# A macaron transformer block on eight cores: the load of the up weights moves from SyncE's queue to ScalarE's

## The chip, the cores and the metric

The kernel runs on the 8 cores of one Trainium2 chip. Each core computes one of eight sequences and shares nothing with the others. The time is that of the slowest core, in device microseconds (us). Five engines work side by side in a core: TensorE (PE; its weight loads are listed as PEld), VectorE (DVE), ScalarE (ACT), GpSimd (POOL) and SyncE (SP), which only issues transfers. Sixteen DMA engines carry out the transfers that SyncE and ScalarE issue.

## What is computed

```python
# x: (8, 512, 128) float32, one sequence of 512 rows per core
x = x + 0.5 * ffn(layernorm(x), w_gate, w_up, w_down)           # front
x = x + attention(layernorm(x), Wq, bq, Wk, bk, Wv, bv, ln_g, ln_b, Wo, bo)
x = x + 0.5 * ffn(layernorm(x), w_gate, w_up, w_down)           # back

def ffn(x, w_gate, w_up, w_down):     # weights int32, 384 hidden units, scaled by 1/127
    gate = x @ (w_gate.T / 127); up = x @ (w_up.T / 127)
    return (silu(gate) * up) @ (w_down.T / 127)
# attention: 16 query heads in 4 groups, 4 key and value heads of 8, causal,
# softmax, an inner layernorm with ln_g and ln_b, then the projection Wo, bo
```

## The kernel before

A core holds its 512 rows as four tiles of 128 rows (tile 0 to 3), and everything stays in SBUF from the first load to the last store. Each engine has a program of its own, written out by hand as a list of steps: `PE_ORDER`, `SCALAR_ORDER`, `VECTOR_ORDER` and `POOL_ORDER` (lines 47 to 99). A step waits on the semaphores of the steps whose results it reads, and an engine never takes a later step of its list ahead of an earlier one.

The loads are issued at the start. SyncE issues ten of them one after the other (lines 286 to 295): tile 0 of the rows, tiles 2 and 3 together (called x2 here), the gate weights `wg`, the up weights `wu`, the down weights `wd`, `wq`, `small`, `wkv`, `bias` and `wo`. ScalarE issues one, tile 1 of the rows (line 511, called x1 here), and then loads its table of functions (line 512). Each of the three weight tensors of the feed-forward part is 128 x 384 int32, 192 KB. Each load has a semaphore that counts 16 when it has landed.

The front feed-forward part of tile i goes as follows. VectorE takes the statistics (`stats`, line 644, then `aggr`), GpSimd raises the variance to the power of -0.5 (`power`), VectorE normalises (`norm`, line 654), and TensorE transposes (`turn`, line 345). ScalarE copies the result as the float16 `high` part (line 532), and VectorE makes the float16 rest `low` (line 659). TensorE multiplies with the gate weights (`gate`: 6 matmuls) and with the up weights (`up`: 6 matmuls), both through the helper on line 313. ScalarE applies silu (line 541), VectorE multiplies by up (`hmul`, line 677), TensorE multiplies with the down weights (`down`), and VectorE adds the residual.

The integer weights become float16 on ScalarE: `gate_weights` (line 516) and `up_weights` (line 520), each waiting for its load. The parts of the lists that matter here are these:

```
PE      ... turn.ln1.0 (warm) turn.ln1.1 (8 warm) gate.front.0 turn.ln1.2 gate.front.1 up.front.0 up.front.1 ...
ScalarE high.ln1.0 gate_weights.0 high.ln1.1 up_weights.0 high.ln1.2 silu.front.0 silu.front.1 down_weights.0 ...
VectorE ... stats.ln1.2 norm.ln1.1 aggr.ln1.2 low.ln1.0 stats.ln1.3 norm.ln1.2 ...
```

The `warm` steps are matmuls on zeros that fill TensorE's time until the first real ones. `stats.ln1.2` is the first step that waits for x2; `norm.ln1.1` and `low.ln1.0` stand behind it in VectorE's list. `gate.front.0` waits for `low.ln1.0` and `gate_weights.0`, `up.front.0` for `up_weights.0`.

Of the kernel before, what the change touches and what calls it, by code (L numbers as in the profile page):

```python
# [191 lines left out]
def macaron(nc, x, wg, wu, wd, wq, small, bias, wkv, wo, out):  # L192
    with ExitStack() as ctx:
        def sb(name, shape, dt=F32):
            return ctx.enter_context(nc.sbuf_tensor(name, [P] + shape, dt))
# [8 lines left out]
        wg_i, wu_i, wd_i = (sb(n, [HIDDEN], I32) for n in ("wg_i", "wu_i", "wd_i"))  # L204
# [56 lines left out]
        def mix_sums(i):  # L261
# [3 lines left out]
        landed = {n: ctx.enter_context(nc.semaphore(f"{n}_landed")) for n in  # L265
                  ("x0", "x1", "x2", "wg", "wu", "wd", "wq", "small", "bias", "wkv", "wo")}
# [4 lines left out]
        def after(*step):  # L271

            return done[step[0]], NTH[step]
# [10 lines left out]
        @block.sync  # L284
        def _(sp):
            sp.dma_start(x_rows[:, 0, :], x[0:P, :]).then_inc(landed["x0"], 16)  # L286
            sp.dma_start(x_rows[:, 2:4, :], x[2 * P:4 * P, :].rearrange("(i p) d -> p i d", p=P)).then_inc(landed["x2"], 16)
            sp.dma_start(wg_i[:, :], wg).then_inc(landed["wg"], 16)
            sp.dma_start(wu_i[:, :], wu).then_inc(landed["wu"], 16)
            sp.dma_start(wd_i[:, :], wd).then_inc(landed["wd"], 16)  # L290
            sp.dma_start(wq_f[:, :], wq).then_inc(landed["wq"], 16)
            sp.dma_start(small_s[:, :], small).then_inc(landed["small"], 16)
            sp.dma_start(wkv_f[:, :, :], wkv).then_inc(landed["wkv"], 16)
            sp.dma_start(bias_f[0:BIAS_ROWS, :], bias).then_inc(landed["bias"], 16)
            sp.dma_start(wo_f[:, :], wo).then_inc(landed["wo"], 16)
            for i in [s[2] for s in VECTOR if s[:2] == ("residual", "back")]:
                sp.wait_ge(*after("residual", "back", i))
                sp.dma_start(out[P * i:P * i + P, :], y[:, i, :]).then_inc(stored, 16)
            sp.wait_ge(stored, 16 * TILES)

        @block.tensor
        def _(pe):
# [17 lines left out]
            def bias_(_):  # L320

                pe.wait_ge(*load_of("wo"))
                pe.wait_ge(*load_of("small"))
                pe.wait_ge(*load_of("bias"))
                pe.wait_ge(ones_set, 1)
                ps = begin("bias", 0)
                part(ps[:, 0:D], par("ln_b").to_broadcast([P, P]), wo_f[:, :], start=True)
                return part(ps[:, 0:D], ones[0:1, :], bias_f[0:1, 2 * P:3 * P])

            def wo_mean(_):  # L330

                pe.wait_ge(*after("wo_g", 0))
                pe.wait_ge(*after("mean", 0))
                return part(begin("wo_mean", 0)[:, 0:D], mean_of[:, :], wo_g[:, :], start=True)
# [174 lines left out]
        def _(act):  # L509
            activate, copy = nc.scalar.activation, nc.scalar.copy  # L510
            act.dma_start(x_rows[:, 1, :], x[P:2 * P, :]).then_inc(landed["x1"], 16)
            nc.scalar.preload_act_table_set("silu_and_others")

            def gate_weights(_):
                act.wait_ge(*load_of("wg"))
                return activate(wg_s[:, :], wg_i[:, :], ACT.Copy, scale=WSCALE)
# [80 lines left out]
        def _(dve):  # L597
# [10 lines left out]
            def mean(_):  # L608
                return v.memset(mean_of[:, :], 1.0 / D)
# [283 lines left out]
```

## Time and profile before

| what | value |
|---|---|
| time, median of 3 runs | 60.64 us (60.56 to 61.14) |
| the profiled execution, its own time | 60.79 us |
| its span, slowest core, first to last instruction | 59.0 us (cores: 58.6 to 59.0) |
| around the span | 1.79 us |
| TensorE busy, slowest core | 53.6 us, 91% |
| VectorE, ScalarE, GpSimd busy | 45.6, 39.8, 23.2 us |
| granted TensorE clock, all cores | 1.000 |
| moved by DMA | 1.50 MB |

Starts in the rows are counted in us from the start of the core's span. The time to landing of a load is counted from the start of its issue. A row in brackets such as [0.66 <-DMA wu_i<-wu] says that the engine was idle for 0.66 us ahead of the instruction and what ended that.

### The profile page before, as it was taken

The page shows a single profiled execution, that of the slowest core. Times are in us where ns is not written, and L with a number is a line of the kernel's source. Part 1 is how long each engine was busy: PE and PEld are TensorE (multiplying, and loading weights), DVE is VectorE, ACT ScalarE, POOL GpSimd, SP SyncE. Part 2 cuts the span into 40 slices and gives each one's busy share as a digit, 9 for nine tenths or more (in the row PEclk, how much of TensorE's full clock was granted, in tenths as well). Part 3 has the DMA queues.
Part 4 walks back from the last instruction along what each step waited for, and adds up shares of the span by engine and source line. Part 5 has one row for each costly group of instructions (what it writes and reads, how often), then busy time and mean ns, then how long its engine had stood idle before and what let it go on. Part 6 is the DMA issues. An engine that isn't in the chain of part 4 may idle for free.

```text
span 59.0 us, 2248 instructions; the slowest of 8 cores (58.6 to 59.0 us)
## 1 busy us (share of the span) xinstructions
PE 53.6 (91%) x827; PEld 40.8 (69%) x827; DVE 45.6 (77%) x132; ACT 39.8 (67%) x84; POOL 23.2 (39%) x57
## 2 busy tenths in 40 slices
PE   1996999999999999998999999999999999969940
PEld 1995689979876676673646675774667967857930
DVE  3464759999496988997998969999974618999730
ACT  1601496149985789699999696779999944536700
POOL 1842899266985596810470000003326600330000
PEclk9999999999999999999999999999999999999999
DMA  0868810000000000000000000000000000000132
GB/s 0 155 70 241 222 54 0 0 0 17 0 0 6 11 0 0 6 0 0 11 0 0 0 11 0 0 0 11 0 0 0 11 0 0 0 11 0 40 94 50
DMA packets 2219, 1.50 MB, mean 26 GB/s; under 512 B 496, under 2 KB 2208, under 8 KB 2208
## 3 DMA queue, kind: packets, MB, share of 16 engines
q1 hardware_dynamic: 2064, 1.29, 9.8%
q8 instruction: 7, 0.11, 0.8%
q10 hardware_dynamic: 144, 0.07, 0.4%
q14 instruction: 4, 0.03, 0.3%
HBM read 1.09 MB, written 0.26 MB: 23 GB/s over the span
## 4 chain that ended last, share of the span: by engine, by line
PE 71%; DVE 8%; DMA 7%; POOL 5%; issue 3%; SPq 1%; ACT 1%; POOLq 0%; DVEq 0%
PE banks L313 65%; DMA x_rows<-x 7%; PE banks L345 4%; PE banks L495 2%; DVE back_hu L677 2%; POOL x_mid L836 1%; DVE back_h L666 1%; DVE ln_xn L654 1%; DVE triples L644 1%; POOL k_diag L829 1%; POOL k_less L802 1%; POOL k_rows L806 1%; SPq L286 1%; ACT q_full L555 1%; DVE x_att L727 1%
## 5 line engine op out<-in xcount | busy, mean ns | idle before, releaser
L581 ACT ACTIVATE probs<-banks 128x1024 f32<-128x1024 f32 (+1 forms) x20 | 18.1, 939 | 2.4 <-PE banks L313 2.3
L702 DVE TENSOR_REDUCE m_part<-banks 128x4 f16<-128x1024 f32 (+7 forms) x16 | 15.3, 986 | 1.7 <-PE banks L313 1.4
L313 PE MATMUL banks<-probs,v_diag 128*32 128x128 f32 x288 | 9.7, 276 | 0.0
L812 POOL TENSOR_TENSOR ln_rstd<-ln_mv,neg_half 128x1 f32<-128x1 f32 x12 | 6.8, 569 | 6.1 <-DVE ln_mv L649 6.1
L313 PEld LDWEIGHTS banks<-probs,v_diag 128*32 128x32 f32 x288 | 7.3, 109 | 1.8 <-issue 1.5
L812 POOL TENSOR_TENSOR inner_rstd<-inner_mv,neg_half 128x1 f32<-128x1 f32 x4 | 2.2, 555 | 15.6 <-DVE inner_mv L649 15.6
L313 PE MATMUL banks<-k_diag,q_rows 64*128 64x512 f16 (+7 forms) x48 | 7.5, 318 | 0.3
L313 PE MATMUL banks<-q_shifted,k_diag 64*128 64x256 f16 x72 | 7.1, 272 | 0.1
L702 DVE TENSOR_REDUCE m_stat<-banks 128x4 f16<-128x256 f32 (+7 forms) x8 | 5.8, 750 | 0.2 <-PE banks L313 0.2
L313 PE MATMUL banks<-warm_zeros 128*128 128x128 f16 x45 | 4.7, 291 | 1.2 <-DVE warm_zeros L599 1.2
L532 ACT CAST ln_high<-banks 128x128 f16<-128x128 f32 x8 | 2.0, 265 | 5.1 <-PE banks L345 5.1
L313 PEld LDWEIGHTS banks<-warm_zeros 128*128 128x128 f16 x45 | 4.4, 141 | 1.3 <-DVE warm_zeros L599 1.2
L313 PEld LDWEIGHTS banks<-k_diag,q_rows 64*128 64x128 f16 x48 | 2.6, 93 | 2.8 <-issue 1.6
L313 PEld LDWEIGHTS banks<-q_shifted,k_diag 64*128 64x128 f16 x72 | 2.8, 94 | 2.4 <-issue 1.6
L313 PE MATMUL banks<-ln_high,wg_s 128*128 128x128 f16 x24 | 4.0, 220 | 0.1
L313 PE MATMUL banks<-wd_s,back_hu 128*128 128x128 f32 x24 | 3.5, 289 | 0.6 <-DVE back_hu L677 0.5
L313 PE MATMUL banks<-ln_low,wg_s 128*128 128x128 f16 x24 | 4.0, 219 | 0.0
L313 PE MATMUL banks<-ln_high,wu_s 128*128 128x128 f16 x24 | 3.7, 219 | 0.1
L659 DVE TENSOR_TENSOR ln_low<-banks,ln_high 128x128 f16<-128x128 f32 x8 | 2.1, 268 | 2.2 <-ACT ln_high L532 2.2
L313 PE MATMUL banks<-ln_low,wu_s 128*128 128x128 f16 x24 | 3.7, 219 | 0.0
L345 PE MATMUL banks<-ident,ln_xn 128*128 128x128 f32 x12 | 3.2, 294 | 0.6 <-DVE ln_xn L654 0.6
L313 PEld LDWEIGHTS banks<-wd_s,back_hu 128*128 128x128 f32 x24 | 3.0, 191 | 1.0 <-DVE back_hu L677 1.0
(117 smaller groups left out, 122.4 us busy)
## 6 DMA issues: line engine op xcount, KB each, us to landing
out<-y SPq DMA_DIRECT2D x4, 64.0 KB, 1.6
wg_i<-wg SPq DMA_DIRECT2D x1, 192.0 KB, 4.2
wu_i<-wu SPq DMA_DIRECT2D x1, 192.0 KB, 5.1
wd_i<-wd SPq DMA_DIRECT2D x1, 192.0 KB, 5.1
x_rows<-x SPq DMA_DIRECT2D x1, 128.0 KB, 4.1
bias_f<-bias SPq DMA_DIRECT2D x1, 72.0 KB, 3.9
x_rows<-x ACTq DMA_DIRECT2D x1, 64.0 KB, 2.5
x_rows<-x SPq DMA_DIRECT2D x1, 64.0 KB, 2.3
```

Of the source, the lines that this page charges most:

```text
L286: sp.dma_start(x_rows[:, 0, :], x[0:P, :]).then_inc(landed["x0"], 16)
L313: return mm(ps, w, x, start=start, stop=True, skip_group_check=True)
L345: return nc.tensor.transpose(begin("turn", name, i)[:, 0:P], rows, ident[:, :])
L495: last = nc.tensor.transpose(ps[:, x, :, :, :], mixed[:, i, x, :], ident[:, :])
L532: return copy(high[name][:, i, :], bank("turn", name, i)[:, 0:P])
L555: return activate(q_full[:, i, :] if i in ON_POOL else q_parts[:, i, 0, :], bank("q", i)[:, 0:P], ACT.Identity, bias=bq_s[:, :])
L581: return activate(probs[w][:, e, :, 0:n, :].rearrange("p a n c -> p a (n c)"), banks("logits", w, e)[:, :, 0:2 * ROWS * n], ACT.Exp)
L644: return v.bn_stats(ln[name]["bn"][:, i, 0:6], source[name](i))
L659: return v.tensor_tensor(low[name][:, i, :], bank("turn", name, i)[:, 0:P], high[name][:, i, :], ALU.subtract)
L677: return v.tensor_tensor(F["hu"][:, i, part], F["h"][:, i, part], ups, ALU.mult)
L702: return v.tensor_reduce(o, banks("scores", t, c)[:, :, 0:WIDE * (z - a)].rearrange("p a (u b k) -> p a b u k", b=IN_PAIR, k=KB), AX.XY, A ...
L812: return g_.tensor_tensor(ln[name]["rstd"][:, i:i + 1], ln[name]["mv"][:, i, 1:2], neg_half[:, :], ALU.pow)
```

## The change

The load of the up weights is taken out of SyncE's list, where it was the fourth, and is issued by ScalarE directly behind the load of tile 1 and ahead of the table of functions. Its size, destination and semaphore stay the same. The six loads that followed it on SyncE each move up by one place.

```diff
             sp.dma_start(x_rows[:, 0, :], x[0:P, :]).then_inc(landed["x0"], 16)
             sp.dma_start(x_rows[:, 2:4, :], x[2 * P:4 * P, :].rearrange("(i p) d -> p i d", p=P)).then_inc(landed["x2"], 16)
             sp.dma_start(wg_i[:, :], wg).then_inc(landed["wg"], 16)
-            sp.dma_start(wu_i[:, :], wu).then_inc(landed["wu"], 16)
             sp.dma_start(wd_i[:, :], wd).then_inc(landed["wd"], 16)
...
             act.dma_start(x_rows[:, 1, :], x[P:2 * P, :]).then_inc(landed["x1"], 16)
+            act.dma_start(wu_i[:, :], wu).then_inc(landed["wu"], 16)
             nc.scalar.preload_act_table_set("silu_and_others")
```

## Rows read from the trace of the kernel before

**Rows 1.** Spans of four of the eight cores.

```profile
core 0: 59.0 us, clock 1.000
...
core 3: 58.6 us, clock 1.000
...
core 6: 59.0 us, clock 1.000
core 7: 58.8 us, clock 1.000
```

**Rows 2.** Chain that ended last, core 0: start, us, what.

```profile
7.72 0.23 issue
```

**Rows 3.** Timeline of ScalarE, core 0: start, us, engine, line, operation.

```profile
0.79 0.40 ACTq L511 DMA_DIRECT2D x_rows<-x  x1
1.22 1.28 ACT L512 ACT_TABLE_LOAD   x1 [1.22 <-PEq L887]
5.83 0.27 ACT L532 CAST ln_high<-banks 128x128 f16<-128x128 f32 x1 [3.33 <-PE banks L345]
6.00 0.53 ACT L516 ACTIVATE wg_s<-wg_i 128x384 f16<-128x384 int32 x1
...
7.33 0.52 ACT L520 ACTIVATE wu_s<-wu_i 128x384 f16<-128x384 int32 x1 [0.66 <-DMA wu_i<-wu]
...
8.66 0.54 ACT L524 ACTIVATE wd_s<-wd_i 128x384 f32<-128x384 int32 x1
```

**Rows 4.** Timeline of TensorE, core 0: first up matmul.

```profile
7.96 0.22 PE L313 MATMUL banks<-ln_high,wu_s 128*128 128x128 f16 x1 [0.23 <-issue]
```

**Rows 5.** Timeline of TensorE, core 3: first up matmul.

```profile
7.53 0.22 PE L313 MATMUL banks<-ln_high,wu_s 128*128 128x128 f16 x1 [0.19 <-issue]
```

**Rows 6.** Timeline of TensorE, core 6: first gate matmul and first up matmul.

```profile
6.62 0.22 PE L313 MATMUL banks<-ln_high,wg_s 128*128 128x128 f16 x1
...
7.99 0.22 PE L313 MATMUL banks<-ln_high,wu_s 128*128 128x128 f16 x1
```

**Rows 7.** Timeline of ScalarE, core 7: the two weight conversions.

```profile
6.21 0.52 ACT L516 ACTIVATE wg_s<-wg_i 128x384 f16<-128x384 int32 x1 [0.54 <-DMA wg_i<-wg]
...
6.79 0.53 ACT L520 ACTIVATE wu_s<-wu_i 128x384 f16<-128x384 int32 x1
```

**Rows 8.** Timeline of TensorE, core 7: first gate matmul and first up matmul.

```profile
6.88 0.22 PE L313 MATMUL banks<-ln_high,wg_s 128*128 128x128 f16 x1 [0.95 <-ACT wg_s L516]
...
7.66 0.22 PE L313 MATMUL banks<-ln_high,wu_s 128*128 128x128 f16 x1
```

**Rows 9.** Timeline of SyncE, core 0: issues.

```profile
1.23 0.42 SPq L287 DMA_DIRECT2D x_rows<-x  x1
1.70 0.46 SPq L288 DMA_DIRECT2D wg_i<-wg  x1
2.20 0.43 SPq L289 DMA_DIRECT2D wu_i<-wu  x1
```

**Rows 10.** DMA issues by line, core 0: size, us from issue to landing.

```profile
wg_i<-wg SPq DMA_DIRECT2D x1, 192.0 KB, 4.1
wu_i<-wu SPq DMA_DIRECT2D x1, 192.0 KB, 5.1
...
x_rows<-x ACTq DMA_DIRECT2D x1, 64.0 KB, 3.0
```

**Rows 11.** Timeline of ScalarE, core 6: the two weight conversions.

```profile
5.95 0.52 ACT L516 ACTIVATE wg_s<-wg_i 128x384 f16<-128x384 int32 x1 [0.31 <-DMA wg_i<-wg]
...
7.36 0.52 ACT L520 ACTIVATE wu_s<-wu_i 128x384 f16<-128x384 int32 x1 [0.74 <-DMA wu_i<-wu]
```

**Rows 12.** Stretches, core 0: busy of each engine, clock, DMA share, GB/s.

```profile
5.25:7.25 2.00, 2.00 (x20) 1.63 (x19) 1.58 (x8) 0.85 (x3) 1.44 (x5) 1.00 1.02 259
```

**Rows 13.** Stretches, core 6, same columns.

```profile
3.75:4.50 0.75, 0.75 (x10) 0.75 (x8) 0.43 (x3) 0.00 (x0) 0.75 (x2) 1.00 0.12 18
```

**Rows 14.** Timeline of VectorE, core 6: statistics of tile 2.

```profile
5.39 0.29 DVE L644 BATCH_NORM_STATS2 triples<-x_rows 128x6 f32<-128x128 f32 x1 [0.76 <-DMA x_rows<-x]
```

## The prediction

> **What bounds the kernel now.** Begin with the page: TensorE is busy for 91% of the span and its clock is granted in full, so a delay at the start is not won back unless something later has slack. The spans of the cores [rows 1] say whether it has. Set against them the start of the first up matmul, the first instruction that needs the moved load. Core 0: 7.96, span 59.0, difference 51.04 us [rows 1, 4]. Core 3: 7.53 and 58.6, 51.07 [rows 1, 5]. Core 6: 7.99 and 59.0, 51.01 [rows 1, 6]. Core 7: 7.66 and 58.8, 51.14 [rows 1, 8]. The start differs by 0.46 us between these cores, the rest by 0.13. So the remainder is a constant of about 51.05 us, and what moves the first up matmul moves the end, one for one. The metric is the slowest core: the latest such start, now 7.99.
>
> Now ask in each core what set that start. In core 0 the chain of waits has a gap at 7.72, just ahead of the first up matmul [rows 2]; ScalarE's timeline tells why: `up_weights` started at 7.33 after 0.66 us of idleness that the up load ended [rows 3]. From conversion to first up matmul it took 7.96 - 7.33 = 0.63 us. Core 7 is the other kind. There ScalarE waited 0.54 us for the gate load and converted at 6.21, so that load landed at 6.2 [rows 7]; TensorE waited 0.95 us for that and began the gate matmuls at 6.88 [rows 8]. `up_weights` followed at 6.79 with no wait [rows 7], and the up matmuls began at 7.66. So there are two routes to the same start:
> - up route: landing of the up load + 0.66 (2.20 + 5.1 = 7.3 to 7.96 in core 0 [rows 4, 9, 10]);
> - gate route: landing of the gate load + 1.46 (6.2 to 7.66 in core 7 [rows 7, 8]). Twelve gate matmuls and a transpose stand ahead of the up matmuls in the list, hence the 0.8 more.
>
> The gate load is therefore the more valuable by 0.8 us: it may be that much earlier and still bind as tightly. In core 0 it lands at 1.70 + 4.1 = 5.8 and the up load at 2.20 + 5.1 = 7.3 [rows 9, 10]; in core 6 ScalarE was idle until either load landed, and converted at 5.95 and 7.36 [rows 11]. The gate route would allow 7.26 and 7.36 there; the up route binds by 0.7 and 0.6.
>
> **The change, part by part.** *ScalarE's issue.* One issue more, some 0.40 to 0.46 us by the neighbouring ones [rows 3, 9], placed at about 1.2. It pushes the table load from 1.22 to about 1.7, and its end from 2.50 to 3.0. Behind it ScalarE is idle to 5.83 [rows 3], so it costs nothing; were that 3.33 us of cover gone, it would cost its 0.45.
>
> *SyncE's queue.* The down weights and the five loads behind them are issued 2.68 - 2.20 = 0.48 us sooner by the spacing of the issues (0.47 to 0.50 [rows 9]). Their first user on ScalarE, the down conversion at 8.66, had no idle time ahead of it [rows 3], so an earlier landing brings nothing. The four stores are untouched. Zero.
>
> *The up load itself.* It is issued at 1.2 in place of 2.20, so a full microsecond sooner, and 0.5 ahead of the gate load at 1.70. Its own wait should shrink, since it only has to land before ScalarE comes to it. This side of the account is worth at most the difference of the routes, 0.6 to 0.7 us in cores 0 and 6. But core 7 gains nothing from it (its gate route binds), so the slowest core would go from 7.99 to at best 7.66: a gain of 0.33 us, no more.
>
> *The gate load.* This is the other side. The same 192 KB that travelled behind the gate load now travels ahead of or beside it. In the bulk of the loading the engines are full: DMA share 1.02 at 259 GB/s between 5.25 and 7.25 in core 0 [rows 12]. One 192 KB load, 196.6 thousand bytes, takes 0.76 us at that rate. The up load's pieces are in line before the gate load's, because they are issued earlier and have only tile 1 ahead of them, while the gate load has tiles 0, 2 and 3. If the two queues are served in turn, the gate load's last piece on each DMA engine comes after the up load's last. Lower end of this cost: the gate load is later by the 0.76 us. Core 7's lands at 6.2 + 0.76 = 6.96 and its up matmuls start at 8.42; with 51.14 behind them its span is 59.5 to 59.6. Upper end: the gate load lands when the up load landed before, as the bytes ahead of it are then the same, 7.3 in cores 0 and 6. Start 8.8, span 59.8. These bounds are +0.5 and +0.8 against 59.0.
>
> Against this stands a stretch in which the engines stand nearly still: 18 GB/s and share 0.12 from 3.75 to 4.50 in core 6 [rows 13]. It is 0.75 us long, at 259 GB/s room for the whole load. If a second queue can move bytes there, the delay of the gate load falls towards zero. The trace of before does not show what holds the engines there, so the cost of the gate load runs from 0 to 0.8 us. I take +0.5 on the end: nearer to the full-rate end, since ScalarE's queue already runs beside SyncE's before that stretch and nothing in the rows says that it keeps running in it. I leave 0.2 off for what may move in the gap.
>
> The Trainium skill, "DMA: Bandwidth & Descriptors", section "Issuing engines are not separate DMA queues", says that transfers from different issuing engines interleave on the same 16 DMA engines and that spreading them only saves issue time. By it the gap would be of no use to the second queue, and the sum would be the upper end, +0.8. Tile 1's load, the one on ScalarE's queue, took 3.0 us [rows 10], which neither confirms nor contradicts it.
>
> *x2.* Tiles 2 and 3 now share the engines with the up load too. `stats.ln1.2` waited 0.76 us for them in core 6 and began at 5.39 [rows 14]; the gate matmuls began 1.23 later, at 6.62 [rows 6], with `low.ln1.0` behind it in VectorE's list. A delay of the full 0.76 there gives 7.38, against 6.96 + 0.68 = 7.64 by the gate load (landing to first gate matmul 0.68 in core 7 [rows 7, 8]). Hidden behind the later gate load; if that isn't late, this becomes the limit.
>
> **The sum.** Span 59.0 + 0.5 = 59.5; with 1.79 around it 61.3 for a profiled execution of 60.79; the median of the runs lies 0.15 below that one, so 61.1 us.
>
> **The rivals.** *The gap is used* (the other side). The up load travels in the still stretch and the gate load keeps its time: 60.64 - 0.33 = 60.3. For it: the second queue holds only two loads, and the stretch is long enough. Against it: x2 and the gate load are themselves held in it. It decides for a gain when the slowest core's gate load lands before 7.99 - 1.46 = 6.5, that is when it is delayed by less than 0.3 us in core 7 and 0.6 in core 6. The Trainium skill, "Perfetto Trace Analysis", section "DMA Optimizations", recommends spreading transfers over engines where descriptor generation is the bottleneck; SyncE's issues at 0.48 us per 192 KB would allow some 400 GB/s, above the 259 of [rows 12], so the trace does not say that it is.
>
> *Half and half.* The delay is about 0.3 to 0.6 and eats what the earlier up load gives: between 60.6 and 60.9.
>
> *A second stall.* The tail of x2 or the gate load meets the still stretch twice, as its last pieces wait behind pieces of the up load that are held. That adds the stretch's 0.75 us to the lower end of +0.5: 61.9.
>
> *The change doesn't do what it says.* If issues from both queues are worked off in one line, the up load stands there ahead of the gate load anyway, and the forecast's upper end holds, 61.4.
>
> **How the numbers follow.** Gate load pushed back (61.1 to 61.4): 0.52. Half and half: 0.23. Gap used: 0.16. Second stall: 0.09. A measurement of this kernel tells about 1%, 0.6 us, from no change. Over 1% slower is above 61.25: less than half of the first case and all of the last, 0.31. Over 1% faster is below 60.03, beyond the 0.33 us that core 7 allows; only an earlier end of the still stretch in all cores gives it, 0.04. Within 1%: 0.65. The range takes in the gap used below and reaches towards the second stall: 60.2 to 61.7.
>
> **What would show it.** Right: ScalarE's idle time before `up_weights` is gone, the one before `gate_weights` has grown to about 1 us, the gate load takes 4.8 to 5.5 us to land in the slow cores, TensorE's wait ahead of the first gate matmul is that of core 7 or longer, and first up matmul to end is still 51.0 to 51.2. Wrong: the gate load's time to landing is unchanged, or VectorE's wait for x2 takes over, or the time after the first up matmul is no longer constant.

## The result and the profile after

The change makes the kernel slower. After it, the median of six runs is 62.89 us (62.47 to 63.22); the kernel before, on the same chip in the same comparison, takes 60.83 us (60.56 to 61.14, six runs). The ratio is 1.033 with an interval of 1.0288 to 1.0372, so 2.06 us or 3.3% are lost where 0.5 us were forecast. The time lies outside the predicted range of 60.2 to 61.7. Medians here are over all runs and ratios over the fast ones alone, as any kernel has executions in a slower state.

The profiled execution of the changed kernel took 62.47 us. The spans of five of its cores, answering to [rows 1]:

```profile
core 0: 60.7 us, clock 1.000
core 1: 60.0 us, clock 1.000
core 2: 59.3 us, clock 1.000
...
core 5: 60.7 us, clock 1.000
core 6: 60.0 us, clock 1.000
```

Before, the eight cores lay between 58.6 and 59.0. Now they fall into three kinds: cores 2, 3 and 4 at 59.3 to 59.5, cores 1 and 6 at 60.0, cores 0, 5 and 7 at 60.5 to 60.7. Each kind shows another cause of delay. In the code for TensorE the line numbers are one lower than before (312 for 313, 344 for 345).

**First kind: the loads.** ScalarE, core 2, columns as in [rows 3], then the first step of VectorE that needs x2, as in [rows 14]:

```profile
1.23 0.46 ACTq L511 DMA_DIRECT2D wu_i<-wu  x1
1.72 1.28 ACT L512 ACT_TABLE_LOAD   x1 [1.72 <-PEq L887]
...
6.49 0.52 ACT L516 ACTIVATE wg_s<-wg_i 128x384 f16<-128x384 int32 x1 [1.00 <-DMA wg_i<-wg]
...
7.07 0.53 ACT L520 ACTIVATE wu_s<-wu_i 128x384 f16<-128x384 int32 x1
```

```profile
5.93 0.29 DVE L644 BATCH_NORM_STATS2 triples<-x_rows 128x6 f32<-128x128 f32 x1 [1.25 <-DMA x_rows<-x]
```

The idle time ahead of `up_weights` is gone and the one ahead of `gate_weights` is 1.00 us. Over all cores the gate conversion starts between 6.26 and 6.92, against 5.57 to 6.21 before. The load that moved most is x2: from its issue to its landing it takes 4.4 to 4.8 us, where it took 2.2 to 4.1 before, 1.05 more on the mean of the eight cores; the gate load takes 0.8 more. VectorE begins with x2 at 5.69 to 6.06, against 4.46 to 5.39 before. Times to landing in core 0, columns as in [rows 10]:

```profile
wu_i<-wu ACTq DMA_DIRECT2D x1, 192.0 KB, 4.7
wg_i<-wg SPq DMA_DIRECT2D x1, 192.0 KB, 5.2
...
x_rows<-x SPq DMA_DIRECT2D x1, 128.0 KB, 4.6
```

The gate load takes 5.2 us in place of 4.1 [rows 10]. TensorE in core 2 shows what that does:

```profile
5.03 0.22 PE L312 MATMUL banks<-warm_zeros 128*128 128x128 f16 x1
6.53 0.33 PE L344 MATMUL banks<-ident,ln_xn 128*128 128x128 f32 x1 [1.28 <-DVE ln_xn L654]
...
7.16 0.22 PE L312 MATMUL banks<-ln_high,wg_s 128*128 128x128 f16 x1
7.22 0.22 PE L312 MATMUL banks<-ln_low,wg_s 128*128 128x128 f16 x1
...
8.26 0.22 PE L312 MATMUL banks<-ln_high,wu_s 128*128 128x128 f16 x1
```

The first up matmul is at 8.26, the span 59.3, the difference 51.04: the constant of the prediction. Cores 3 and 4 give 51.0 and 51.1. But note the second line: TensorE stands idle for 1.28 us ahead of the transpose of tile 1, because `norm.ln1.1` stands behind `stats.ln1.2` in VectorE's list and that waits for x2.

**Second kind: VectorE is held.** In cores 1 and 6 the first up matmul is no later (8.14 and 8.23), yet 51.9 and 51.8 us follow it. VectorE in core 1, then GpSimd in core 1:

```profile
8.52 1.62 DVE L654 TENSOR_SCALAR ln_xn<-x_rows,ln_mv,ln_rstd 128x128 f32<-128x128 f32 x1
8.89 1.25 DVE L677 TENSOR_TENSOR front_hu<-front_h,banks 128x384 f32<-128x384 f32 x1
```

```profile
8.34 0.30 POOL L760 TENSOR_SCALAR_AFFINE_SELECT mask_s<-warm_zeros 64x128 bf16<-64x128 f16 x1
8.60 0.28 POOL L772 CAST pair_rows<-small_s 128x128 f16<-128x128 f32 x1
8.84 0.33 POOL L789 COPY wv_s<-wkv_f 128x16 f32<-128x16 f32 x2
9.11 0.94 POOL L749 MEMSET m_stat<- 128x1024 f32 x1
```

`norm.ln1.3` takes 1.62 us and ends at 10.14, some 0.1 us behind the end of GpSimd's memset at 10.05; the multiplication behind it ends at the same time. In all five cores in which this step takes over 1 us (0, 1, 5, 6 and 7) it ends 0.08 to 0.10 us behind the end of that memset. In core 2 the same step takes 0.35 us:

```profile
8.65 0.35 DVE L654 TENSOR_SCALAR ln_xn<-x_rows,ln_mv,ln_rstd 128x128 f32<-128x128 f32 x1
8.91 0.55 DVE L677 TENSOR_TENSOR front_hu<-front_h,banks 128x384 f32<-128x384 f32 x1
```

The Trainium skill, "SBUF — State Buffer", section "SBUF: two separate sides", says that VectorE and GpSimd share one pair of ports as an exclusive lock, where the loser is blocked and not slowed. The ends at 10.05 and 10.14 agree with a block. Here it runs on across GpSimd's instructions from 8.60 to 10.05, and why core 2's step slipped past the same train of copies isn't shown by the rows.

**Third kind: TensorE at 1.2 GHz.** TensorE in core 5:

```profile
5.38 0.31 PE L312 MATMUL banks<-warm_zeros 128*128 128x128 f16 x1
6.38 0.48 PE L344 MATMUL banks<-ident,ln_xn 128*128 128x128 f32 x1 [0.68 <-DVE ln_xn L654]
6.65 0.95 PE L312 MATMUL banks<-warm_zeros 128*128 128x128 f16 x7
...
7.39 0.31 PE L312 MATMUL banks<-ln_high,wg_s 128*128 128x128 f16 x1
7.50 0.31 PE L312 MATMUL banks<-ln_low,wg_s 128*128 128x128 f16 x1
...
8.89 0.31 PE L312 MATMUL banks<-ln_high,wu_s 128*128 128x128 f16 x1
...
10.49 0.24 PE L312 MATMUL banks<-ln_low,wg_s 128*128 128x128 f16 x1
10.56 0.22 PE L312 MATMUL banks<-ln_high,wg_s 128*128 128x128 f16 x1
```

For comparison TensorE in core 1, its first gate matmul and first up matmul:

```profile
7.36 0.22 PE L312 MATMUL banks<-ln_high,wg_s 128*128 128x128 f16 x1 [0.35 <-ACT wg_s L516]
...
8.14 0.22 PE L312 MATMUL banks<-ln_high,wu_s 128*128 128x128 f16 x1
```

Read the distance of neighbouring starts. In core 2 it is 0.055 to 0.06 us for 128 columns, the level of 2.4 GHz; here it is 0.107, about twice as much, the level of 1.2 GHz. So it goes from the first gate matmul to 10.49. The first up matmul comes 1.50 us behind the first gate matmul where core 1 needs 8.14 - 7.36 = 0.78, a loss of 0.72. Behind it stand (10.49 - 8.89) / 0.107 = 15 more slow matmuls at 0.05 each, 0.78. This second part is the whole of why 51.81 us follow the first up matmul in place of 51.05. The held `norm.ln1.3`, which this core has too (1.23 us), adds nothing to it: experiment 2 takes the hold away, and its cores at this level still have 51.3 to 51.6 us behind that matmul, as much as their 5 to 10 slow matmuls explain.

The low level shows in two forms. In core 5 the granted clock reads 1.000 all the same, and the first lines above show that it didn't fall in the idle time: the warm matmul ahead of that was slow already (0.31 us, in core 2 it took 0.22), and so were the seven behind it (0.95 us in all). TensorE had not yet come up to 2.4 GHz when it fell idle, and it then came up only at 10.5; in cores 0 and 7 likewise, at 10.0 to 10.2. In the other form TensorE has been at 2.4 GHz and the granted clock falls; experiment 3 shows that one. It is the form of the other executions: in five of the six runs of the changed kernel a core has a mean granted clock of 0.972, and it is the slowest one, with 61.0 to 61.4 us of span. Of the 24 runs of the kernel before that stand beside the experiments below, three have a core at such a clock or lower.

### The profile page after: what moved, and what is told of

It is laid out like the page before. It is cut to its first block, busy times and chain, and to the rows that moved or that the text cites. A ratio compares the mean times of both kernels' runs of the same rounds, so it can differ in the third digit from the quotient of the medians.

```text
span 60.7 us, 2248 instructions; the slowest of 8 cores (59.3 to 60.7 us)
## 1 busy us (share of the span) xinstructions
PE 55.3 (91%) x827; PEld 42.7 (70%) x827; DVE 46.2 (76%) x132; ACT 40.0 (66%) x84; POOL 23.1 (38%) x57
## 4 chain that ended last, share of the span: by engine, by line
PE 71%; DVE 8%; DMA 7%; POOL 5%; issue 3%; ACT 1%; SPq 1%; POOLq 0%; DVEq 0%
PE banks L312 65%; DMA x_rows<-x 7%; PE banks L344 4%; PE banks L494 2%; DVE back_hu L677 2%; POOL x_mid L836 1%; DVE back_h L666 1%; DVE ln_xn L654 1%; DVE triples L644 1%; POOL k_diag L829 1%; POOL k_less L802 1%; POOL k_rows L806 1%; ACT q_full L555 1%; SPq L286 1%; DVE x_att L727 1%
## 5 line engine op out<-in xcount | busy, mean ns | idle before, releaser
L312 PE MATMUL banks<-warm_zeros 128*128 128x128 f16 x45 | 5.4, 313 | 1.2 <-DVE warm_zeros L599 1.2
L312 PEld LDWEIGHTS banks<-warm_zeros 128*128 128x128 f16 x45 | 4.9, 150 | 1.3 <-DVE warm_zeros L599 1.2
L312 PE MATMUL banks<-ln_high,wg_s 128*128 128x128 f16 x24 | 4.7, 250 | 0.1
L312 PE MATMUL banks<-ln_low,wg_s 128*128 128x128 f16 x24 | 4.7, 247 | 0.0
L312 PE MATMUL banks<-ln_high,wu_s 128*128 128x128 f16 x24 | 4.4, 243 | 0.0
L312 PE MATMUL banks<-ln_low,wu_s 128*128 128x128 f16 x24 | 4.4, 243 | 0.0
```

The lines of the kernel that those rows point to most:

```text
L312: return mm(ps, w, x, start=start, stop=True, skip_group_check=True)
```

## The experiments

Each was timed against the kernel before in the same comparison. The edits are against the changed kernel unless the text says otherwise; `warm` steps are matmuls of zeros whose result nobody reads.

**1. The fill ahead of the transpose.** Seven of the existing warm matmuls move to where TensorE idles.

```diff
-    turn.ln1.0/6 warm.37/7 turn.ln1.1/0 warm.38/7 ... warm.44/7 gate.front.0/6
+    turn.ln1.0/6 warm.37/7 warm.38/7 ... warm.44/7 turn.ln1.1/0 gate.front.0/6
```

> The changed kernel, with seven of the eight warm matmuls moved from behind the transpose of tile 1 to ahead of it, so that TensorE works while that transpose waits for tiles 2 and 3. Clock theory (the longer idle time on that wait keeps TensorE at 1.2 GHz in some cores until about 10 us, and this makes the slowest cores): no core has the first gate matmuls 0.107 us apart, all have 0.055; the slowest core comes down from 60.7 to 60.0, the level of cores 1 and 6, and the time from 62.9 to between 61.9 and 62.2. Load theory alone (the later landing of the gate load is the whole cost): the clock is incidental and the time stays at 62.9, within 0.3.

Measured: 63.14 us median of four runs between 61.77 and 64.75, beside 61.18 for the kernel before; too scattered for a ratio. The run of 61.77 has no core at a low clock and its slowest core at 60.0; each of the other three has one to three cores at 0.973 or below. Inconclusive: seven matmuls at 0.055 are 0.4 us, less than the wait, of which 0.52 to 1.03 us are left in the profiled execution.

**2. The memset out of the way.** `m_zero.0` moves up in GpSimd's list to behind `spread.1`.

```diff
-    masks.0 spread.1 power.ln1.0 ... masks.1 pair.0 v_weights.0
-    m_zero.0 k_weights.0 ...
+    masks.0 spread.1 m_zero.0 power.ln1.0 ... masks.1 pair.0 v_weights.0
+    k_weights.0 ...
```

> The changed kernel, with GpSimd's memset of m_stat (0.95 us) moved from behind its work of tile 3 to its idle time before 4 us. Port theory (in cores 1, 6, 0, 5 and 7 VectorE's normalisation of tile 3 does not get through until that memset has ended, 1.2 to 1.6 us in place of 0.35, and this costs 0.75 us): the normalisation of tile 3 takes 0.35 to 0.45 us in all cores, cores at full clock end at 59.3 to 59.6, and cores at low clock at 60.0 to 60.7, so the time falls to between 62.0 and 62.7. Clock theory alone: the low clock cores don't change, 62.9 within 0.2.

Measured: 63.16 us (62.85 to 63.67), ratio 1.0315 (1.0273 to 1.0358), above the 62.0 to 62.7 that were expected. The same core 1 as above:

```profile
9.29 0.34 DVE L654 TENSOR_SCALAR ln_xn<-x_rows,ln_mv,ln_rstd 128x128 f32<-128x128 f32 x1
9.54 0.55 DVE L677 TENSOR_TENSOR front_hu<-front_h,banks 128x384 f32<-128x384 f32 x1
```

The step takes 0.34 to 0.51 us in all eight cores: the collision is gone. The time isn't, since the slowest core is one with slow matmuls (61.4 us, core 2). The collision sets the time only where no core has lost the clock, and without it the loss is nearly the whole of the changed kernel's (1.0315 beside 1.033).

**3. Both edits**, that is, the two above together.

> Both edits together. If clock and port are the whole of what the prediction missed, all cores end at 59.3 to 59.7 and the time is 61.1 to 61.4, that is the 61.1 to 61.4 of the forecast, which priced the later gate load only. If something else is at work, it stays above 61.7.

Measured: 62.98 us (62.53 to 63.22), ratio 1.0286 (1.0233 to 1.0338). Seven cores end at 58.9 to 59.6, core 6 at 61.5. Its stretches, columns as in [rows 12]:

```profile
6.00:7.00 1.00, 0.00 (x0) 0.00 (x0) 0.47 (x3) 0.08 (x1) 0.00 (x0) 1.00 1.10 343
7.00:8.00 1.00, 0.75 (x7) 0.49 (x7) 0.70 (x5) 0.94 (x3) 0.75 (x2) 1.00 0.51 144
8.00:9.00 1.00, 0.84 (x9) 0.63 (x8) 0.55 (x4) 0.58 (x3) 1.00 (x4) 0.81 0.00 0
9.00:10.00 1.00, 1.00 (x12) 1.00 (x10) 0.54 (x2) 0.97 (x3) 1.00 (x6) 0.50 0.00 0
10.00:11.00 1.00, 1.00 (x13) 1.00 (x11) 0.97 (x3) 0.20 (x1) 0.46 (x3) 0.50 0.00 0
```

TensorE does nothing from 6 to 7, and the granted clock falls to half within 8 to 9, when TensorE has work again. A mean clock of 0.972 over 61.5 us is 0.028 x 61.5 = 1.7 us of clock lost; 61.5 - 1.7 = 59.8 is near the other seven cores. One core of eight is enough, since the metric is the slowest. The expected 61.1 to 61.4 were missed as the seven matmuls don't fill the wait: it is still 1.21 us in this core. That the low clock follows on the idleness is only an order in time here; experiments 5, 8 and 11 test it as a cause.

**4. x2 off the path to the transpose.** VectorE's list takes what needs only tile 1 first.

```diff
-    ... norm.ln1.0 stats.ln1.2 norm.ln1.1 aggr.ln1.2 low.ln1.0 stats.ln1.3
+    ... norm.ln1.0 norm.ln1.1 low.ln1.0 stats.ln1.2 aggr.ln1.2 stats.ln1.3
```

> The changed kernel, with VectorE's statistics of tile 2 moved behind the normalisation of tile 1 and the low part of tile 0, so that nothing of tiles 0 and 1 waits for the load of tiles 2 and 3. Theory that the load of tiles 2 and 3 is what is late: the transpose of tile 1 starts near 5.4 to 5.8 as in the kernel before, TensorE is not idle ahead of it, the clock is full; what is left is the gate load, first up matmul at landing + 1.46, at most 8.4, span 59.5, and the collision on VectorE where the gate load is late: 61.2 to 62.0. If only the gate load counted, no gain over 62.9 except where low part of tile 0 came last.

Measured: 62.85 us (62.26 to 63.19), ratio 1.0263 (1.0196 to 1.033). The transpose starts at 5.06 to 6.25 again, but the first gate matmul still waits for its weights, which land at 6.36 to 7.12. The idle time has only moved to behind the transpose; in three of four runs a core shows the low clock, and the run without one took 62.26. The wait is cured, the idleness is not.

**5. The idleness filled.** Experiment 4's order, experiment 2's memset, and 20 more warm matmuls ahead of the first gate matmul. The loads are those of the changed kernel.

```diff
-    ... turn.ln1.1/0 warm.38/7 ... warm.44/7 gate.front.0/6
+    ... turn.ln1.1/0 warm.38/7 ... warm.44/7 warm.45/7 ... warm.64/7 gate.front.0/6
```

> The changed kernel with the statistics of tile 2 moved back as in the run with that edit, the memset of m_stat moved to GpSimd's early idle time, and 20 warm matmuls more (1.1 us at full clock) between the transpose of tile 1 and the first gate matmuls. Clock theory (idle TensorE time between 5 and 7.5 us lets the granted clock fall to half for some 3 us in one or a few cores, and such a core is the slowest of the eight, at 60.9 to 61.4): with the idle time filled no core shows a granted clock of 0.972, the slowest core is one with a late gate load, 59.6 to 60.1, and the time is 61.4 to 61.9. Theory that the later loads alone make 62.9: stays at 62.7 or more, as the extra matmuls take nothing away.

Measured: 61.39 us (61.37 to 61.41), ratio 1.0071 (1.0026 to 1.0117). No core of any run shows a low clock; the slowest core is at 59.6 or 59.7 in every run. ScalarE and TensorE in core 5:

```profile
6.78 0.52 ACT L516 ACTIVATE wg_s<-wg_i 128x384 f16<-128x384 int32 x1 [1.37 <-DMA wg_i<-wg]
```

```profile
5.33 1.67 PE L312 MATMUL banks<-warm_zeros 128*128 128x128 f16 x27
7.44 0.22 PE L312 MATMUL banks<-ln_high,wg_s 128*128 128x128 f16 x1 [0.44 <-ACT wg_s L516]
```

The gate load is as late as in the changed kernel, or later, and the first up matmul is at 8.22 to 8.94. Still 1.5 us come back. What is left, 0.4 us over the 60.98 of before in that comparison, is the nearest to what the loads alone cost. It isn't that cost by itself: VectorE's list and the memset differ too, and in cores 1, 2, 3, 4 and 6 the gate matmuls follow the warm ones without idle time, up to 0.5 us after their weights were ready, so the fill itself costs some of it.

**6. The same order of bytes from SyncE alone.** The kernel before, with `wu` second in SyncE's list.

```diff
             sp.dma_start(x_rows[:, 0, :], x[0:P, :]).then_inc(landed["x0"], 16)
+            sp.dma_start(wu_i[:, :], wu).then_inc(landed["wu"], 16)
             sp.dma_start(x_rows[:, 2:4, :], x[2 * P:4 * P, :].rearrange("(i p) d -> p i d", p=P)).then_inc(landed["x2"], 16)
             sp.dma_start(wg_i[:, :], wg).then_inc(landed["wg"], 16)
-            sp.dma_start(wu_i[:, :], wu).then_inc(landed["wu"], 16)
```

> The kernel before, all loads of SyncE on SyncE, but the up weights second in its list, ahead of tiles 2 and 3. Order theory (what costs is that the up load's bytes go ahead of tiles 2 and 3 and of the gate load, on whichever queue): tiles 2 and 3 land at 5.8 to 6.5 and the gate load at 6.5 or later, as in the changed kernel, and the time is 62.5 to 63.5. Queue theory (a second queue with a large load disturbs the first): the load of tiles 2 and 3 is later only by its 0.48 us of issue and the time is below 62.

Measured: 63.36 us (62.75 to 63.8), ratio 1.0347 (1.0244 to 1.0449). VectorE's wait for x2 and TensorE's for that, core 7:

```profile
6.93 0.29 DVE L644 BATCH_NORM_STATS2 triples<-x_rows 128x6 f32<-128x128 f32 x1 [2.17 <-DMA x_rows<-x]
```

```profile
7.53 0.33 PE L345 MATMUL banks<-ident,ln_xn 128*128 128x128 f32 x1 [1.83 <-DVE ln_xn L654]
```

One queue gives the same loss as two. So it is the place of the up load's bytes ahead of x2 and the gate weights that counts, not who issues them. The Trainium skill, "DMA: Bandwidth & Descriptors", section "Issuing engines are not separate DMA queues", has transfers of all issuing engines interleave on the same 16 DMA engines; 1.0347 beside 1.033 agrees.

**7. The up load issued behind the table load.**

```diff
             act.dma_start(x_rows[:, 1, :], x[P:2 * P, :]).then_inc(landed["x1"], 16)
-            act.dma_start(wu_i[:, :], wu).then_inc(landed["wu"], 16)
             nc.scalar.preload_act_table_set("silu_and_others")
+            act.dma_start(wu_i[:, :], wu).then_inc(landed["wu"], 16)
```

> The changed kernel, with the up load issued on ScalarE behind the table of functions, at about 2.5 us in place of 1.2. Order theory: it is now behind the gate load's issue at 1.70, so tiles 2 and 3 and the gate load land as in the kernel before (4.6 to 5.4 and 5.5 to 6.3), the up load at 7.0 to 7.5; time within 0.4 of the kernel before, no low clock beyond its own. Queue theory: the gate load is late again, 6.2 to 6.9, and the time above 62.

Measured: 63.17 us (62.16 to 63.69), ratio 1.026 (1.0148 to 1.0373). The premise failed. ScalarE, core 0:

```profile
1.22 1.28 ACT L511 ACT_TABLE_LOAD   x1 [1.22 <-PEq L887]
1.25 0.43 ACTq L512 DMA_DIRECT2D wu_i<-wu  x1
```

The issue goes out at 1.25, beside the table load and not behind it. For the up load the run is a repeat of the changed kernel, and it says nothing of a later issue.

**8. That one with experiment 4's order and experiment 2's memset.** By the rows above, the up load being issued at 1.25 in both, this is experiment 5 without its 20 warm matmuls, but for the table load, which is 0.5 us earlier and has over 2 us of idle time behind it.

> As the last one, with the statistics of tile 2 behind the normalisation of tile 1 and the memset of m_stat early. If the waits for tiles 2 and 3 and the collision on VectorE cost the kernel before something in its worst cores, this is 0.2 to 0.5 us faster than it; if the up load alone sets its start, equal within 0.2.

Measured: 63.44 us (62.92 to 63.83), ratio 1.0403 (1.0311 to 1.0494), against 61.39 for experiment 5 on the same chip. Twenty matmuls of zeros take 2.0 us off the time. Without them TensorE in core 3 idles for 2.2 us ahead of the gate matmuls, its granted clock is 0.50 from 9 to 12, and the span is 62.0. This pair is the cleanest evidence that TensorE's idle time ahead of the gate matmuls is what costs the clock.

**9. The up load issued at 2.13.** ScalarE waits for a step of VectorE first.

```diff
             act.dma_start(x_rows[:, 1, :], x[P:2 * P, :]).then_inc(landed["x1"], 16)
+            act.wait_ge(*after("mean", 0))
             act.dma_start(wu_i[:, :], wu).then_inc(landed["wu"], 16)
```

> The changed kernel, with ScalarE waiting for VectorE's memset of mean_of (ends at 2.1 us) ahead of the issue of the up load, so that it is issued at about 2.2, when the kernel before issued it, but from ScalarE's queue. Order theory (its place in time, ahead of the gate load, is what costs): tiles 2 and 3 land at 4.6 to 5.4 and the gate load at 5.5 to 6.3 as in the kernel before; the up load shares with the down load, issued at the same time, 7.3 to 7.7; time 60.9 to 61.6. Queue theory (a large load on the second queue gets its turns beside the gate load even if issued later): the gate load lands at 6.3 or later and the time is 62 or more.

Measured: 61.83 us (61.69 to 62.16), ratio 1.0147 (1.0065 to 1.0229). ScalarE in core 4:

```profile
5.79 0.53 ACT L517 ACTIVATE wg_s<-wg_i 128x384 f16<-128x384 int32 x1
...
8.01 0.52 ACT L521 ACTIVATE wu_s<-wu_i 128x384 f16<-128x384 int32 x1 [1.54 <-DMA wu_i<-wu]
```

x2 is there at 4.32 to 5.48, the gate conversion starts by 6.18 in six cores (6.63 and 6.95 in the others), and no core shows 0.972. Now the up load is the late one, 8.01 here against 7.33 before [rows 3]. The down weights, issued at 2.21 in place of 2.68, travel beside it; that they are what delays it is likely and not tested. The time lies between the two expectations, above the 61.6 of the one and below the 62 of the other. The same 192 KB have to give way to something: ahead they cost x2 and the gate weights, behind they come late themselves.

**10. Experiment 5 with the memset where it was.**

> The changed kernel with the statistics of tile 2 moved back and the 20 warm matmuls more, but with the memset of m_stat where it was. Port theory: in some cores the normalisation of tile 3 is held until the memset has ended, to 1.2 us or more, such a core ends at 60.0 to 60.4, and the time is 61.8 to 62.2 against the 61.4 measured with the memset early. If the collision is hidden under the late gate load, 61.4 again.

Measured: 62.14 us (61.8 to 62.31), ratio 1.0172 (1.0098 to 1.0245), no low clock. In the profiled execution the step is held in one core, number 5:

```profile
8.73 1.72 DVE L654 TENSOR_SCALAR ln_xn<-x_rows,ln_mv,ln_rstd 128x128 f32<-128x128 f32 x1
```

That core has 60.0 - 8.36 = 51.6 us behind its first up matmul, where experiment 5 has 50.9 in its core 5: 0.75 us, as in the changed kernel. The medians put 0.6 us on it (1.0172 less 1.0071), but their intervals overlap a little, and core 2 reached 59.9 with the step at 0.35 and its first up matmul at 9.13.

**11. The fill alone.** Fourteen warm matmuls more ahead of the transpose of tile 1, nothing else.

```diff
-    turn.ln1.0/6 warm.37/7 turn.ln1.1/0 warm.38/7 ...
+    turn.ln1.0/6 warm.37/7 warm.45/7 ... warm.58/7 turn.ln1.1/0 warm.38/7 ...
```

> The changed kernel with one edit: 14 warm matmuls more between the transposes of tile 0 and tile 1. Clock theory: the idle time on tile 1's transpose is filled, no or hardly any core at 0.972, the slowest cores are those of the collision on VectorE, 60.0 to 60.3, time 61.8 to 62.2, so 0.8 to 1 us less than the changed kernel. If the clock is not the cause, 62.9 or more.

Measured: 61.87 us (61.74 to 61.99), ratio 1.0141 (1.0064 to 1.0218). No low clock in four runs. TensorE in core 5:

```profile
5.38 1.60 PE L312 MATMUL banks<-warm_zeros 128*128 128x128 f16 x15
6.82 0.29 PE L344 MATMUL banks<-ident,ln_xn 128*128 128x128 f32 x1
```

The transpose is 0.4 us later than in the changed kernel's core 5, and the core ends 0.8 us earlier. One line with no useful work in it regains 1 us of the 2.06. VectorE's step is still held in cores 0, 4, 5 and 7 (1.03 to 1.65 us), which is most of the distance to experiment 5.

**12. A version meant to beat the kernel before.** The kernel before, with x2 split so that tile 3 travels behind `wu`; `stats.ln1.3` and its `aggr` behind `low.ln1.2`; `norm.ln1.1` and `low.ln1.0` ahead of `stats.ln1.2`; in GpSimd's list the memset early and `masks.1` ahead of `power.ln1.3`.

```diff
-            sp.dma_start(x_rows[:, 2:4, :], x[2 * P:4 * P, :].rearrange("(i p) d -> p i d", p=P)).then_inc(landed["x2"], 16)
+            sp.dma_start(x_rows[:, 2, :], x[2 * P:3 * P, :]).then_inc(landed["x2"], 16)
             sp.dma_start(wg_i[:, :], wg).then_inc(landed["wg"], 16)
             sp.dma_start(wu_i[:, :], wu).then_inc(landed["wu"], 16)
+            sp.dma_start(x_rows[:, 3, :], x[3 * P:4 * P, :]).then_inc(landed["x3"], 16)
```

> The kernel before, with the load of tiles 2 and 3 split: tile 2 stays second on SyncE, tile 3 goes behind the up load. VectorE takes tile 3's statistics after the low part of tile 2, and the memset of m_stat runs early. The gate and up loads have 64 KB less ahead of them, 0.25 us at 259 GB/s, but one more issue of 0.48 us on SyncE ahead of nothing that binds. If bytes ahead of the up load set the start, first up matmul 0.2 to 0.3 earlier and 60.6 to 60.8 against 61.0; if the still stretch between 3 and 4.7 us sets it, no change.

Measured: 62.2 us (62.18 to 62.73, six runs), ratio 1.0203 (1.0143 to 1.0263). The expected 60.6 to 60.8 were missed. The gate load did land early (conversion at 5.8 to 6.0), but VectorE in core 0 shows the new bound:

```profile
8.28 0.28 DVE L645 BATCH_NORM_STATS2 triples<-x_rows 128x6 f32<-128x128 f32 x1
...
9.47 0.35 DVE L655 TENSOR_SCALAR ln_xn<-x_rows,ln_mv,ln_rstd 128x128 f32<-128x128 f32 x1 [0.67 <-POOL ln_rstd L813]
9.73 0.55 DVE L678 TENSOR_TENSOR front_hu<-front_h,banks 128x384 f32<-128x384 f32 x1
```

The statistics of tile 3 and the wait for GpSimd's power behind them stand ahead of the first multiplication by up, which begins at 9.73 in place of 8.56 or so before. No version beat the kernel before.

## Why the prediction was wrong

**The mechanism of the loads: right.** The gate load and x2 are pushed back, the wait ahead of `up_weights` is gone, the one ahead of `gate_weights` is 0.37 to 1.34 us, and the gate load takes 4.5 to 5.2 us to land. In the cores at full clock the first up matmul is at 8.14 to 8.38; the latest before was 7.99.

**The term of the loads, +0.5: right in size.** The latest start of a core at full clock moved by 0.4 us. The cores in which nothing but the loads is at work, 2, 3 and 4, end at 59.3 to 59.5, and the sum had 59.5. Experiment 5, whose loads are those of the changed kernel, is 0.4 us above its kernel before, with the reservations made there. The rate argument's own ends were +0.5 to +0.8, with the still stretch as the way to less. By the stretches of all eight cores, some 17 KB more than before moved between 3.75 and 4.50 (80 GB/s on the mean for 58), and about 50 KB more up to 4.50; a quarter of the load's 192 KB, so a part of the room was used.

**ScalarE's issue and SyncE's later loads, zero: right.** The table load ends at 3.0 and ScalarE is then idle for 2.2 us or more.

**x2, "hidden behind the later gate load": wrong.** It was weighed against the first gate matmul alone, and there it was indeed no later than the gate load in most cores. But `norm.ln1.1` stands behind it, so TensorE has nothing between the last warm matmul and the transpose of tile 1: 0.44 to 1.37 us of idleness, where before it was 0.17 to 0.6 in three cores and nothing in the other five. That VectorE's wait for x2 would take over was one of the prediction's own signs of being wrong. A load that is hidden for the end of a chain may be what starves the engine in the middle of it.

**"Its clock is granted in full", carried over from before: the step that failed.** The sum let TensorE idle longer at 6 to 7 us and priced that idleness at its length. It costs more, in TensorE's clock: the matmuls run at half speed to 10.0 to 10.5 in three cores of the profiled execution, and in the five other executions of the changed kernel one core has a mean granted clock of 0.972. In the traces of experiments 3 and 8 that is the mean of a core whose granted clock falls to 0.50 for some 3 us. Experiments 5 and 8, which have no held step, differ by 2.0 us; experiment 11 against the changed kernel, both with the held step, by 1.0 to 1.2 (1.0141 for 1.033). With the chance of it in each core and the slowest of eight as metric, it hits nearly every run.

**"The remainder is a constant of about 51.05 us": wrong in five cores of eight.** It was read off starts between 7.53 and 7.99. It still holds in cores 2, 3 and 4, at starts of 8.26 to 8.38, so the later start alone doesn't break it. In cores 1 and 6 `norm.ln1.3` met GpSimd's copies and memset and was held, which costs 0.75 us (experiments 2, 5 and 10); in cores 0, 5 and 7 the slow matmuls make the difference. This too was among the prediction's signs of being wrong. The second stall, the rival that came nearest at 61.9, is still 1 us short, and the cores that have only the loads against them show no such stall.

**Added up.** The parts don't add, since the slowest core sets the time. Loads and fill: 0.4 us (experiment 5, 1.007). With the held step: 0.9 to 1.0 (experiments 10 and 11, 1.017 and 1.014). With the low clock and no held step: 1.9 (experiment 2, 1.0315). With all three: 2.06 (1.033). So the low clock explains some 1.5 us of the loss, and the held step next to nothing once a core has lost the clock; it becomes the limit when the clock is repaired.

**Open.** What decides which core loses the clock. The rows show a part: core 2 (1.28 us idle, full speed) had come up to 2.4 GHz before its idle time and core 5 (0.68 us) had not. In the kept traces eleven cores run slow at a granted clock of 1.000 to about 10 us, and in all eleven the warm matmuls on both sides of the idle time were slow. It is no rule, as cores 1 and 3 were slow ahead of theirs and quick behind it, and in nine cores of the experiments the granted clock fell from the high level. Nor is it settled what lets `norm.ln1.3` slip past GpSimd: in core 2 it started 0.2 us ahead of `pair.0` and took 0.35, in core 1 it started 0.08 ahead and took 1.62, but in core 0 before it started 0.01 behind and took 0.36. In experiment 10 GpSimd's starts in cores 1 and 5 agree to 0.01 us, and the step took 0.34 in one and 1.72 in the other.

## What to carry to other kernels

An earlier issue slot on another queue is no new bandwidth: ask which loads the moved bytes now stand ahead of, and follow every one of them to the engine that waits in the middle of the chain, not only to the end. Idle time of TensorE near the start can have a second price, its clock, so a delay there is to be filled with matmuls of zeros before it is judged; and a remainder found constant over half a microsecond of shift is only known to be constant over that half. Where the metric is the slowest of eight cores, read all eight: a core of the first kind alone would have shown 0.5 of the 2 us.

## What the hardware showed that was not expected

- The granted clock of a core can read 1.000 while its matmuls are 0.107 us apart for 128 columns, half the rate of its neighbours at 0.055. The distance of starts is the safer reading.
- The granted clock fell after an idle stretch, not in it: in experiment 3 it was still 1.00 in the idle 6 to 7 and in 7 to 8, and 0.50 from 9 to 11, with TensorE busy for the whole of these. In core 5 of the changed kernel it was another form: TensorE was slow already ahead of its idle time, and stayed so to 10.5.
- A DMA issue written behind a load of ScalarE's table went out at 1.25, beside the table load of 1.22 to 2.50; written ahead of it, it pushed the table load to 1.72.
- A VectorE instruction of 0.35 us was held to 1.62 us, until GpSimd's memset had ended. In the kernel before it took 0.34 to 0.44 in all eight cores.
